# Cross-attention steps on 64-row TensorE products, with keys projected for each pair of heads

## What was changed

- The key weights are no longer folded into the query's. For every pair of heads, keys are projected from the context (project_k, five products on each half of the rows, in two parts), split into K2H and K2L by ScalarE and VectorE, and kept for the whole step: head 0 of 64 rows in rows 0 to 63, head 1 in 64 to 127. The context for this is held as two halves of the keys (cA for 64 of its 96 components, cE for the other 32, twice).
- All score and maximum products are two products of 64 rows each, one for each head, in their own row halves and banks. The maximum is subtracted by a fourth product of ones and mR.
- A value product is two products of up to 64 keys each, into psO and psM; VectorE adds the two banks afterwards (join_values).
- Tiles have 124 keys. A maximum covers 2 x 402 scores, and there are eight in a step.
- Score groups and key parts take turns in the two pairs of banks (ring).
- The output products and the query of a later step share psS with the maxima and run at the end of a step. The weights of keys and queries are turned for pairs by products with the identity, and the key weights are loaded in 12 pieces.
- GpSimd also splits the key weights in each step and keeps to groups.

```diff
--- before.py
+++ after.py
-    LAST = M - (KT - 1) * P
+    KP = (M + KT - 1) // KT
+    KP += KP % 2
+    LAST = M - (KT - 1) * KP
+    assert P - 32 < LAST <= KP and P - 32 < KP <= P
+    HALF = (M + 1) // 2
+    HALF += HALF % 2
+    JW = (HALF + 1) // 2
+    JW += JW % 2
+    PARTS = [slice(0, JW), slice(JW, HALF)]
+    LOW = P // 2
...
+        cA = [sb(f"cA{a}", [P, HALF], F32R) for a in "HL"]
+        cE = [sb(f"cE{a}", [P, HALF], F32R) for a in "HL"]
+        wk = [[sb(f"wk{a}{i}", [P, P], F32R) for i in range(2)] for a in "HLE"]
...
+        f2 = Phase(sem, 2, P, CT, [tiles[i:i + 2] for i in range(0, KT, 2)],
+                   [(t, min(i * SW, M - SW)) for i in range(SC) for t in range(NT)])
...
+        pace = [(0, 0, 0), (0, 0, 1), (1, 1, 1), (0, 1, 1), (0, 1, 1), (0, 0, 0), (0, 0, 0)]
...
+        ring, ring_of = [], {}
+        for step in range(NS):
+            for g in range(f2.G):
+                ring_of["scores", step, g] = len(ring)
+                ring.append((f2.exp_done, 2 * (f2.G * step + g + 1)))
+                if g < 2 and step + 1 < NS:
+                    ring_of["keys", step + 1, g] = len(ring)
+                    ring.append((f2.k_lo, 2 * (step + 1) + g + 1))
...
-                sp.dma_start(cT_in[:, :], ctxT[b]).then_inc(ld_ctx, 16)
-                sp.dma_start(c_in[:, 0:KT - 1, :],
-                             ctxN[b, 0:(KT - 1) * P, :].rearrange("(k p) c -> p k c", p=P)).then_inc(ld_ctx, 16)
-                sp.dma_start(c_in[0:LAST, KT - 1, :], ctxN[b, (KT - 1) * P:M, :]).then_inc(ld_ctx, 16)
+                for hh, r in enumerate(own):
+                    keys = slice(hh * HALF, min(M, (hh + 1) * HALF))
+                    n = keys.stop - keys.start
+                    sp.dma_start(cA_in[r, 0:n], ctxT[b, 0:DH, keys]).then_inc(ld_ctx, 16)
+                    for i in range(2):
+                        e = slice(r.start + i * (CT - DH), r.start + (i + 1) * (CT - DH))
...
-            load_raw(raw_b[1], CT, wkT2, ld_raw[0])
+            for hh, r in enumerate(own):
+                for o, c in copies:
+                    sp.dma_start(raw_b[1][r, :, o:o + c.stop - c.start],
+                                 wkT2[:, hh * H // 2:(hh + 1) * H // 2, c]).then_inc(ld_raw[0], 16)
...
+                if n == 0:
+                    for j in range(WG // 2):
+                        p, o = WG // 2 * r + j, j * BANK
+                        for i, w in enumerate((raw_b[0][:, p, :], raw_b[1][:, p, 0:P], raw_b[1][:, p, P:2 * P])):
+                            last = mm(psS[:, o + i * P:o + (i + 1) * P], w, ident[:, :], start=True, stop=True)
...
+            def project_query(f, s):
...
+                o, wH, wL = qbank(f, s), wst[0][e][:, 0, :], wst[1][e][:, 0, :]
+                mm(o, wH, kT[0][par][:, :], start=True, stop=False)
+                mm(o, wL, kT[0][par][:, :], start=False, stop=False)
+                mm(o, wH, kT[1][par][:, :], start=False, stop=True).then_inc(f.q_ps, 1)
...
+            def project_k(f, s, j):
+                bank, keys = key_bank(s, j), PARTS[j]
+                n = keys.stop - keys.start
+                pe.wait_ge(f.kprep, s // NP + 1)
+                pe.wait_ge(f.w_rdy, s + 1)
+                if s > 0:
+                    ring_free(ring_of["keys", s, j])
+                wH, wL, wE = (wk[a][s % 2] for a in range(3))
+                terms = [(wH, cA[0]), (wL, cA[0]), (wH, cA[1]), (wE, cE[0]), (wE, cE[1])]
+                for i, (w, c) in enumerate(terms):
+                    for hh, r in enumerate(own):
+                        last = mm(bank[:, hh * BANK:hh * BANK + n], w[r, :], c[r, keys],
+                                  start=(i == 0), stop=(i == len(terms) - 1))
+                last.then_inc(f.k_ps, 1)
...
-            def max_scores(f, s, e, par, c):
-                pe.wait_ge(f.s_used, f.C * s + c)
+            def max_scores(f, s, c):
+                n = f.C * s + c
+                if n:
+                    pe.wait_ge(f.s_used, n)
                 if c == 0:
                     pe.wait_ge(f.q_hi, s + 1)
...
+                    if s:
+                        pe.wait_ge(f.m_rdy, s)
+                        pe.wait_ge(f.q_lo, s + 1)
+                    if s >= 3:
+                        pe.wait_ge(f.ev_rdy, 2 * (s - 2))
+                t, k0 = f.chunks[c]
+                pe.wait_ge(f.k_hi, 2 * s + (1 if k0 + SW <= JW else 2))
+                for hh, r in enumerate(own):
+                    last = mm(psS[:, hh * BANK:hh * BANK + SW], qH[slot(f, s)][r, t * P:(t + 1) * P],
+                              K2H[s % 2][r, k0:k0 + SW], start=True, stop=True)
                 last.then_inc(f.s_ps, 1)
 
...
-            def score_tiles(f, s, e, par, g):
-                pe.wait_ge(f.exp_done, 2 * (f.G * s + g) + 1)
+            def score_tiles(f, s, g):
+                e, n = slot(f, s), ring_of["scores", s, g]
+                kH, kL, buf = K2H[s % 2], K2L[s % 2], f.stbuf[n % 2]
+                def product(keys, queries, first=False, last=False):
+                    for i, (k, rows) in enumerate(f.groups[g]):
+                        for hh, r in enumerate(own):
+                            done = mm(buf[0:rows, hh * BANK + i * NQ:hh * BANK + (i + 1) * NQ], keys(r, k, rows),
+                                      queries[r, 0:NQ], start=first and i == 0,
+                                      stop=last and i == len(f.groups[g]) - 1)
+                    return done
+                def keys_of(t):
+                    return lambda r, k, rows: t[r, k * KP:k * KP + rows]
+                ring_free(n)
                 if g == 0:
                     pe.wait_ge(f.q_hi, s + 1)
+                    pe.wait_ge(f.k_hi, 2 * s + 2)
+                product(keys_of(kH), qH[e], first=True)
+                if g == 0:
+                    pe.wait_ge(f.k_lo, 2 * s + 2)
+                product(keys_of(kL), qH[e])
+                if g == 0:
                     pe.wait_ge(f.q_lo, s + 1)
...
+                product(keys_of(kH), qL[e])
+                if g == 0:
+                    pe.wait_ge(f.m_rdy, s + 1)
+                product(lambda r, k, rows: ones[r, 0:rows], mR, last=True).then_inc(f.st_ps, 1)
...
+            def values(f, s, g):
+                gg, par = f.G * s + g, at(s)[3]
+                b = gg % 2
+                n = len(f.groups[g])
+                pe.wait_ge(f.exp_done, 2 * gg + 2)
                 if g == 0:
...
+                    if s == 0:
+                        pe.wait_ge(f1.o_sb, NS + 2)
+                        pe.wait_ge(f.q_lo, 2)
+                    else:
+                        pe.wait_ge(f.o_sb, s)
+                        pe.wait_ge(f.o_sum, s)
+                    if s % NP == 0:
+                        pe.wait_ge(f.cv_rdy, s // NP + 1)
+                def product(v, w, probs, first=False, last=False):
+                    for i, (k, rows) in enumerate(f.groups[g]):
+                        for bank, r in ((psO, slice(0, LOW)), (psM, slice(LOW, rows))):
+                            done = mm(bank[0:w, :].rearrange("p (h q) -> p h q", h=2), v[r, k, 0:w],
+                                      tile_of(probs, r, i), start=first and g == 0 and i == 0,
+                                      stop=last and g == f.G - 1 and i == n - 1)
+                    return done
+                product(cv[0][par], CT + 1, PH[b], first=True)
+                product(cv[1][par], CT, PH[b])
+                pe.wait_ge(f.pl_rdy, gg + 1)
+                product(cv[0][par], CT + 1, PL[b], last=True).then_inc(f.av_done, 1)
...
+            def side_products(f, s):
+                more = s + 1 < NS
+                def out(k):
+                    return psS[:, OB + k * (D + 1):OB + (k + 1) * (D + 1)]
+                if more:
+                    turn_max(f, s + 1)
+                else:
+                    pe.wait_ge(f.m_rdy, NS)
+                    pe.wait_ge(f.ev_rdy, 2 * (NS - 2))
+                if s >= 1:
+                    project_pair(f, s - 1, range(1, 2 * NT), out)
+                if more:
+                    pe.wait_ge(f.m_rdy, s + 2)
+                if s >= 1:
+                    project_pair(f, s - 1, range(1), out).then_inc(f.op_ps, 1)
+                if s + 2 < NS:
+                    project_query(f, s + 2)
...
+                def maxima(g, place):
+                    if more:
+                        for c in spread[g][place]:
+                            max_scores(f, s + 1, c)
+                if s >= 1:
+                    values(f, s - 1, f.G - 1)
+                score_tiles(f, s, 0)
                 if more:
...
+                    project_k(f, s + 1, 0)
                 for g in range(1, f.G):
...
+                    if g == 2:
+                        if more:
+                            project_k(f, s + 1, 1)
+                        if s == 2 and NB > 1:
+                            pe.wait_ge(f.s_used, f.C * (s + 1) + spread[g][0].start)
```

(202 more changed lines are left out.)

551 lines of the change are left out of this document (267 added, 284 removed).

## The program it belongs to

```python
def _attn(x, ctx, Wq, Wk, Wv, Wo, bo):
    q = (x @ Wq).reshape(b, n, HEADS, DHEAD)
    k = (ctx @ Wk).reshape(b, m, HEADS, DHEAD)
    v = (ctx @ Wv).reshape(b, m, HEADS, DHEAD)
    sim = jnp.einsum('bihd,bjhd->bhij', q, k) * scale
    attn = jax.nn.softmax(sim, axis=-1)
    out = jnp.einsum('bhij,bjhd->bihd', attn, v).reshape(b, n, INNER)
    return out @ Wo + bo

h = _ln(x, g1, be1)
x = _attn(h, h, Wq1, Wk1, Wv1, Wo1, bo1) + x
h = _ln(x, g2, be2)
x = _attn(h, context, Wq2, Wk2, Wv2, Wo2, bo2) + x
h = _ln(x, g3, be3)
y = h @ Wp + bp
a, gate = (y[..., :FF_HID], y[..., FF_HID:])
x = a * jax.nn.gelu(gate, approximate=False) @ W2 + b2 + x
```

## The kernel as it stood

| | before |
|---|---|
| time, median of 3 runs (us) | 492.0 (491.12 to 492.76) |
| the profiled execution's own time (us) | 492.65 |
| its span on the slowest core, core 3 (us) | 490.8 |
| granted TensorE clock, mean of core 3 | 0.997 |
| busy PE / PEld / DVE / ACT / POOL (us) | 481.7 / 396.1 / 373.7 / 317.8 / 145.3 |
| chain that ended last, share of PE / DVE | 91% / 3% |
| turned maxima of the cross steps (L402), first and last start (us) | 111.4, 452.7 |
| DVE maximum of a self step, 128x1024 (L969), mean (ns) | 1224 |
| first folded weight product (L347), start (us) | 30.44 |
| packets on the load queue in the first 60 us | 6766, 46.5% of 16 engines |

### Its profile

The page is one execution under the profiler, slowest core; times in us unless marked ns, Lnnn a source line. Parts: engine busy times, 40 slices in busy tenths (PEclk is TensorE's granted clock), DMA queues, the critical chain, the costliest instruction groups (busy, mean ns, idle before and its releaser), DMA issues.

```text
span 490.8 us, 7871 instructions; the slowest of 8 cores (488.3 to 490.8 us)
## 1 busy us (share of the span) xinstructions
PE 481.7 (98%) x2800; PEld 396.1 (81%) x2800; DVE 373.7 (76%) x645; ACT 317.8 (65%) x461; POOL 145.3 (30%) x207
## 2 busy tenths in 40 slices
PE   8899999999999999999999999999999999999997
PEld 8799999976777877787877877777878787787776
DVE  3699788778977878787877787787878787778354
ACT  3578788745675666656666666676666656666663
POOL 4249988555303030303020123112010101011011
PEclk9899999999999999999999999999999999999999
DMA  7930004200000000000000000000000000000000
GB/s 189 216 62 3 1 1 103 65 3 1 0 1 1 0 1 0 2 0 2 0 1 0 1 0 2 1 1 0 1 0 0 3 0 1 0 1 0 1 1 23
DMA packets 10066, 8.47 MB, mean 17 GB/s; under 512 B 5868, under 2 KB 9068, under 8 KB 10028
## 3 DMA queue, kind: packets, MB, share of 16 engines
q1 hardware_dynamic: 9596, 7.83, 7.5%
q10 hardware_dynamic: 432, 0.14, 0.1%
HBM read 7.71 MB, written 0.26 MB: 16 GB/s over the span
## 4 chain that ended last, share of the span: by engine, by line
PE 91%; DVE 3%; issue 3%; ACT 1%; DMA 1%; POOL 0%; POOLq 0%; DVEq 0%; ACTq 0%
PE psS L392 10%; PE psO L500 10%; PE psO L507 10%; PE psO L502 10%; PE psB L465 5%; PE psB L463 5%; PE psB L462 5%; PE psA L465 5%; PE psA L463 5%; PE psA L462 5%; PE psA L426 3%; PE psB L531 3%; PE psM L531 3%; PE psM L367 1%; PE psM L371 1%
## 5 line engine op out<-in xcount | busy, mean ns | idle before, releaser
L974 DVE TENSOR_REDUCE mx<-psS 128x1 f32<-128x402 f32 x256 | 137.5, 568 | 46.0 <-PE psS L392 45.6
L1016 DVE TENSOR_TENSOR PL<-Pf,PH 128x1024 fp32r<-128x1024 f32 (+1 forms) x123 | 148.6, 1208 | 19.8 <-ACT PH L835 18.2
L1419 POOL TENSOR_TENSOR xacc<-osum,xacc 128x256 f32<-128x256 f32 x30 | 30.0, 1001 | 278.2 <-ACT osum L821 160.6
L833 ACT ACTIVATE Pf<-psB 128x1024 f32<-128x1024 f32 (+1 forms) x56 | 54.0, 964 | 54.6 <-PE psB L465 54.3
L833 ACT ACTIVATE Pf<-psA 128x1024 f32<-128x1024 f32 (+1 forms) x56 | 54.0, 965 | 52.0 <-PE psA L465 51.8
L500 PE MATMUL psO<-PH,cvH 128*97 128x512 f32 (+1 forms) x208 | 85.8, 413 | 0.5 <-ACT osb L842 0.5
L502 PE MATMUL psO<-PH,cvL 128*96 128x512 f32 (+1 forms) x208 | 81.9, 394 | 0.0
L392 PE MATMUL psS<-cTH,qH 96*128 96x402 f32 x256 | 74.6, 352 | 1.3 <-issue 1.0
L507 PE MATMUL psO<-PL,cvH 128*97 128x512 f32 (+1 forms) x208 | 66.4, 394 | 0.0
L392 PEld LDWEIGHTS psS<-cTH,qH 96*128 96x128 f32 x256 | 47.9, 189 | 16.1 <-issue 2.1
L835 ACT ACTIVATE PH<-psA 128x1024 fp32r<-128x1024 f32 (+1 forms) x56 | 53.6, 957 | 0.0
(11 more groups left out here) (181 smaller groups left out, 859.2 us busy)
## 6 DMA issues: line engine op xcount, KB each, us to landing
cT_in<-in_ctxT SPq DMA_DIRECT2D x2, 600.4 KB
c_in<-in_ctxN SPq DMA_DIRECT2D x2, 576.0 KB
wvo<-in_wo SPq DMA_DIRECT2D x1, 512.0 KB, 11.1
raw_b<-in_wqT SPq DMA_DIRECT2D x2, 256.0 KB, 9.9
raw_a<-in_wo SPq DMA_DIRECT2D x2, 256.0 KB, 5.8
wqk<-in_wp SPq DMA_DIRECT2D x1, 512.0 KB, 3.6
wqk<-in_wq SPq DMA_DIRECT2D x1, 384.0 KB, 5.5
wqk<-in_wk SPq DMA_DIRECT2D x1, 384.0 KB, 6.3
```

The source lines that it names most:

```text
L833: nc.scalar.activation(Pf[b][0:rows, 0:w], src, ACT.Exp).then_inc(f.exp_done, 1)
L974: nc.vector.tensor_reduce(mx[:, f.chunks[c][0], i:i + 1], psS[:, c % 2 * BANK:c % 2 * BANK + SW], AX.X, ALU.max).then_inc(f.s_used, 1)
L1016: nc.vector.tensor_tensor(PL[b][0:rows, 0:w], Pf[b][0:rows, 0:w], f32(PH[b][0:rows, 0:w]), ALU.subtract).then_inc(f.pl_rdy, 1)
L1419: nc.gpsimd.tensor_tensor(xacc[par][:, :, :], osum[hh][:, :, :], xacc[par][:, :, :], ALU.add).then_inc(f.add_done, 1)
```

## Measured

The kernel now needs 24.0% more time.

| | before | after |
|---|---|---|
| time, median (us) | 492.35 | 610.26 (608.83 to 611.86, 4 runs) |
| ratio, with 95% interval | | 1.240 (1.236 to 1.244) |
| span of the profiled execution, slowest core (us) | 490.8 | 610.1 |
| last turned maximum of the cross part, start of its product (us) | 452.8 | 572.1 |
| first turned maximum of the cross part, start of its product (us) | 111.5 | 124.1 |

The account below looks back on a forecast made before the run. TensorE was taken to bound the kernel before; after, VectorE at 20.3 us a step against TensorE's 20.0, with 21.4 expected. The sum was 492 - 22 (cross steps) + 8 (part ahead) = 478 us, 8 in 10 between 461 and 495.

Parts of the forecast that it names:

- products on 64 rows run side by side: TensorE, cross steps: paired products overlap, 0.117 us a pair of 256 columns; scores 6.1 us instead of 9.05, maxima 1.5 instead of 3.0.
- VectorE's prices: VectorE, each cross step: eight maxima about 0.99 us each, low keys 2.0 us, joining the two value banks 0.7.
- the stated terms: VectorE's 18.5 us a step before, maxima 7.9 for 9.1, low keys plus 2.0, joining plus 0.7, query 0.3 back; stated sum 20.3.
- its terms: TensorE's 22.75 us step before, scores 6.1 for 9.05, maxima 1.5 for 3.0, query 0.35 less, keys plus 1.85; about 20.0.
- so the two engines can't both stay full: I expect 21.4 us a step: Cross steps: maxima in four of seven groups share one pair of banks; 342 us in all, 22 less.
- The strongest way to end slower: VectorE's dense stretch (14.2 us) and TensorE's rest (8.3) without overlap, 22.5 us a step, late loads 12 us: 500 us; slower overall 0.17.
- The part ahead of the cross steps: Self part's key projections and full-row weight products, some 4 us, and about 5,000 more short load packets; together 8 us more.

## Review

### Why the prediction was wrong

Forecast was 478 us, between 461 and 495; measured was 610.3, slower by 24%, and the direction was wrong.

The main cause: TensorE, which had run without a gap, stood still 93 of the 448 us of fifteen cross steps (355 us busy), 61.5 us of that waiting for VectorE to read a maximum out of the one pair of banks that all maxima now share. Two other products into these banks waited 5.8 us for the same reason. Spreading the eight maxima of a step over five groups in place of four, and letting VectorE read the second ahead of a low part of the keys, with the same work on every engine, took 68 of the 118 us back (610.3 to 542.6 us), and the waits for maxima fell from 61.5 to 24.2 us; moving only the first of eight by one place took 36 (574.3 us). No run gave the maxima a second pair of banks; that one pair makes a late read cost TensorE time is read from the waits.

Point by point:

- That products on 64 rows run side by side was right. Four of 256 columns start every 0.23 us, a pair of 400 every 0.18, and both halves of a value product start within 0.01 us of each other. The Trainium skill says the same in "TensorE: Matmul & The Clock Gate", Part 3 on packing small matmuls: products in different row groups overlap; the trace agrees.
- VectorE's prices were right: 0.99 us forecast and 0.994 measured for a maximum of 804, 0.98 to 0.99 for each half of the keys' low part, 0.69 for joining the value banks. The sums built on them were a little off: VectorE was put at 20.3 us a step, where the stated terms add up to 19.7 and 19.4 was measured (291.1 us in 15 steps); TensorE was put at about 20.0, where its terms add up to 19.8. So the two had about the same to do, where the forecast had VectorE with more.
- The step that failed is "so the two engines can't both stay full: I expect 21.4 us a step". It added the work of each engine, about 20 us, and allowed 1.1 us for the overlap that would be lost. A step took 29.86 us: TensorE was busy 23.7 of it and stood still 6.2. The busy time is 3.7 us above the forecast 20.0. About 1.6 us of that is the half clock: with products of zeros in the longest wait and a clock of 1.00, TensorE's own products took about 22 us a step (380.2 us busy, less 15 x 3.3). The rest isn't separated; one part is that TensorE fills anew behind each wait, where the next product starts 0.29 us after the pair of a maximum and not 0.18. The prediction named the one pair of banks and how many maxima stand in a group, but not what stands ahead of each on VectorE. Before, the two banks took maxima in turn, 402 columns each, so that TensorE could write one while VectorE read the other; TensorE waited 0.7 us for anything in fifteen steps. After, a maximum fills both banks, and the read of the first one in each step stood behind a low part of the probabilities that waits for ScalarE and a low part of the keys that waits for TensorE's key product and ScalarE's copy. In one step this held TensorE for 2.86 us. The order of the instructions could be read from the source.
- "PSUM — Partial Sum Buffer" of the Trainium skill, in its section on bank collisions, has it that two engines may not use one bank in the same partitions at the same time, so software must order them. No run here shows a collision; what the runs show is the price of that order with one pair of banks.
- The strongest way to end slower, VectorE's dense stretch and the rest of TensorE's step one after the other, was put at 500 us. It looked at the right place, the groups with the maxima, but at the wrong mechanism: it counted work. With the maxima cut to a quarter of their columns VectorE had 5 us less to do in a step and the step gained 2.2 us (578.7 us).
- The clock was not in the forecast at all. Behind the 2.86 us wait the granted clock was 0.50 for 3 us, the lower of the two levels (1.2 GHz). With products of zeros in that wait it stayed at 1.00 and the kernel took 599.8 us, so it costs at least 10 us; the added products held TensorE some 0.3 us a step too long.
- The part ahead of the cross steps was put at 8 us more and measured 12.6 (first turned maximum at 124.1 for 111.5 us). The short packets were there: 12,262 on the load queue in the first 60 us for 6,766, and GpSimd waited 8.2 us for the context. How the 12.6 us divide between loads and added products wasn't tried.
- Left open too is whether some order of the change beats 492 us. The best place of the maxima tried gave 542.6 us. With the maxima also at a quarter it was 520.0, with 19.4 us still spent waiting for ScalarE's exponentials at the turn of the steps; computing those earlier on ScalarE, with the full maxima, took the kernel from 542.6 to 560.3 us: the first maximum of a step then waited for the query's low part, in the maxima's banks (9.0 us in all), and the granted clock fell from 0.99 to 0.97 in the mean.

### What to carry to other kernels

When TensorE has no gaps, its time is the sum of its products, and a change that shortens the sum is only worth it if the gaps stay closed: before adding up work, take each buffer that a producer reuses and walk back through the reader's own instruction order to see what it waits for first. A product made twice as wide over all its banks is also a buffer less. And where no engine is full, as here with 65% beside 82%, look at the order of the instructions before their length: moving the maxima was worth 68 us here, cutting VectorE's reads to a quarter of the columns 32.

### What the runs showed of the hardware

- Behind a wait of 2.86 us TensorE's granted clock was 0.50 for 3 us; behind waits of 1.15 us and less in the same step it was 0.99 to 1.00. "TensorE: Matmul & The Clock Gate" of the Trainium skill, Part 1, describes these two states, an idle one at 1.2 GHz and a busy one at 2.4; the trace agrees. The length of a single wait doesn't tell it: with ScalarE's exponentials moved ahead at the turn of a step, the clock fell to 0.50 in a step where waits of 1.12 and 0.65 us followed each other.
- Adding 14 products of zeros to each of 15 steps, 3.3 us of TensorE time a step, made the kernel 10.4 us faster.
- The first products behind a wait cost more than in a stream: behind a wait of 1.15 us, at a granted clock of 1.00, the next product started 0.29 us after the pair of a maximum, where it is 0.18 in a stream. Such a wait thus costs TensorE about 0.1 us more than its own length.
